# Half of the attention values reach the other half of the partitions by a permutation matmul, and the output matmuls run in another order

**Profile.** The page is one execution under the profiler, slowest core; times in us unless marked ns, Lnnn a source line. Parts: engine busy times, 40 slices in busy tenths (PEclk is TensorE's granted clock), DMA queues, the critical chain, the costliest instruction groups (busy, mean ns, idle before and its releaser), DMA issues. The chain is left out here.

```text
span 3170.7 us, 57568 instructions
## 1 busy us (share of the span) xinstructions
PE 2892.0 (91%) x22016; PEld 2427.7 (77%) x22016; DVE 2385.4 (75%) x5327; ACT 1093.8 (34%) x2433; POOL 1480.0 (47%) x1239
## 2 busy tenths in 40 slices
PE   6998998998986999999999958999999969999997
PEld 6877887887784888888888847777777757777776
DVE  5878878877874766766676668888888867888887
ACT  2333333434332222222222213333333324444443
POOL 6766666666664655555555523222222212333333
PEclk8999999999997999999999979999999989999999
DMA  3101101101103101100111021101111010111111
GB/s 110 45 19 44 37 19 39 37 21 37 38 11 92 43 24 44 48 28 26 43 48 29 20 64 49 44 27 40 44 44 44 30 49 23 56 44 54 56 44 53
DMA packets 131938, 132.16 MB, mean 42 GB/s; under 512 B 56016, under 2 KB 131664, under 8 KB 131664
## 3 DMA queue, kind: packets, MB, share of 16 engines
q1 hardware_dynamic: 131664, 128.48, 13.3%
HBM read 78.13 MB, written 50.33 MB: 41 GB/s over the span
## 5 line engine op out<-in xcount | busy, mean ns | idle before, releaser
L1339 POOL TENSOR_TENSOR l_prob<-l_prob,l_mx 128x512 f32<-128x512 f32 x192 | 200.6, 1045 | 733.7 <-DVE l_mx L1178 733.7
L680 POOL TENSOR_TENSOR l_hlo<-l_hf,l_hhi 128x576 fp32r<-128x576 f32 (+1 forms) x192 | 261.7, 1387 | 367.2 <-DVE l_hhi L477 255.6
L490 DVE TENSOR_TENSOR l_val<-l_ring,l_vec 64x384 f32<-64x384 f32 x512 | 284.5, 556 | 119.4 <-PE l_ring L281 109.1
L281 PE MATMUL l_ring<-whi,l_hlo 128*128 128x384 f32 x1152 | 264.2, 338 | 8.7 <-POOL l_hlo L680 8.7
L281 PE MATMUL l_ring<-whi,l_hhi 128*128 128x384 f32 x1152 | 270.0, 343 | 2.0 <-POOL wlo L79 2.0
L281 PE MATMUL l_ring<-wlo,l_hhi 128*128 128x384 f32 x1152 | 263.0, 337 | 0.0
L294 PE MATMUL l_ctx<-l_val,l_dt 128*64 128x385 f32 (+1 forms) x768 | 222.6, 593 | 41.3 <-DVE l_dt L634 35.6
L959 PE MATMUL l_ring<-l_hhi,whi 128*128 128x512 f32 x576 | 233.5, 405 | 19.9 <-DVE l_hlo L1158 19.9
L1103 ACT ACTIVATE l_prob<-l_prob 128x512 f32<-128x512 f32 x192 | 120.8, 629 | 350.9 <-POOL l_prob L1339 350.9
L959 PE MATMUL l_ring<-l_hlo,whi 128*128 128x512 f32 x576 | 229.2, 398 | 0.0
L959 PE MATMUL l_ring<-l_hhi,wlo 128*128 128x512 f32 x576 | 229.1, 398 | 0.0
(11 more groups left out here) (182 smaller groups left out, 6946.1 us busy)
## 6 DMA issues: line engine op xcount, KB each, us to landing
x<-l_za SPq DMA_DIRECT2D x24, 768.0 KB, 3.9
x<-l_zb SPq DMA_DIRECT2D x24, 768.0 KB, 3.5
l_xa<-x SPq DMA_DIRECT2D x32, 384.0 KB, 3.1
l_xb<-x SPq DMA_DIRECT2D x32, 384.0 KB, 3.2
l_xa<-x SPq DMA_DIRECT2D x16, 768.0 KB, 4.9
l_xb<-x SPq DMA_DIRECT2D x16, 768.0 KB, 6.1
out<-l_za SPq DMA_DIRECT2D x8, 768.0 KB, 3.5
out<-l_zb SPq DMA_DIRECT2D x8, 768.0 KB, 3.6
```

Of the source, the lines that this page charges most:

```text
L281: mm = nc.tensor.matmul(bank(k)[:, 0:D], hh[:, c, first:first + P], ww[:, c, :], start=(j == 0), stop=(j == len(terms) - 1))
L490: ins = nc.vector.tensor_tensor(out, bank(k)[half, 0:D], bias[half, :], ALU.add)
L680: nc.gpsimd.tensor_tensor(hlo[:, c, :], hf[:, c, :], hhi[:, c, :], ALU.subtract).then_inc(lo_done, 1)
L1339: nc.gpsimd.tensor_tensor(row, row, mx[:, c, ts, :].rearrange("p t h -> p (t h)").unsqueeze(2) .broadcast_to([P, 2 * HP, S]), ALU.subtract)\
```

**Starting point.**

- median of 3 runs: 3171.8 us (3170.3 to 3172.54)
- the profiled execution: its time, its span: 3172.54 us, 3170.7 us
- TensorE (PE) busy: 2892.0 us, 91% of the span
- VectorE (DVE) busy: 2385.4 us, 75%
- GpSimd (POOL), ScalarE (ACT) busy: 1480.0 us (47%), 1093.8 us (34%)
- mean granted TensorE clock: 0.965

**Task.**

```python
# layer 2 (with an output projection)
q, k = heads(x @ Wq.T), heads(x @ Wk.T)
v = heads(x @ Wv.T + bv)
a = softmax(q @ k.T * D**-0.5 + adj)          # a row whose scores are all 0 gives 0
y = (a @ v).reshape(B, N, D) @ Wo.T + bo
# layer 3 (masked, no output projection)
q, k, v = heads(x @ Wq + bq), heads(x @ Wk + bk), heads(x @ Wv + bv)
s = q @ k.T / sqrt(32) + beta * adj
y = softmax(where(adj > 0, s, -9e15)) @ v
```

**Modification.** In both `heads_pass` layers:

- VectorE still runs four instructions of 64x192 for each tile. The two pieces that stay in their half go to `val` as before. The two that change it go to a new SBUF tile `vside`, in the half in which they already are.
- A new constant `swap` (the identity rolled by 64) is the weight of one float32 matmul of 192 columns for each tile, which moves the halves of `vside` into a `pt` bank across (`sides` on TensorE).
- ScalarE copies the two halves from that bank to `val` (`sides` on ScalarE, two ACTIVATE of 64x192).
- The `pt` banks have a use more, so `rows_transposed` of chunk 2 waits for `side_evac` of tile 2, and `probs_transposed` of tile 0 for all four.
- The loop of `outputs` has the graph outside and the pair inside: the six matmuls of graph 2t, then the six of graph 2t+1.
- A fifth constant is loaded at the start of the program.

```diff
@@ rows_transposed
                     else:
-                        pe.wait_ge(pt_evac, count(2 * T * (n - 1)))
-                        if project:
-                            pe.wait_ge(olo_done, count(T * (n - 1)))
+                        pe.wait_ge(side_evac, count(T * n - 1))
@@ tensor engine
+            def sides(n, ts):
+                for t in ts:
+                    if project and t == 0:
+                        pe.wait_ge(olo_done, T * n)
+                    pe.wait_ge(v_evac, T * n + t + 1)
+                    if t >= 2:
+                        pe.wait_ge(side_evac, T * n + t - 1)
+                    nc.tensor.matmul(pt[t % 2][:, 0:PAIRS * HD], sh.swap[:, :],
+                                     vside[:, t % 2, :, :].rearrange("p m f -> p (m f)"),
+                                     start=True, stop=True).then_inc(side_done, 1)
@@ probs_transposed
+                if t == 0:
+                    pe.wait_ge(side_evac, T * (n + 1))
                 for half in range(2):
-                    pe.wait_ge(pt_evac, max(2 * (T * n + t) - 1 + half, 0))
-                    if project:
-                        pe.wait_ge(olo_done, T * n)
+                    if t:
+                        pe.wait_ge(pt_evac, 2 * (T * n + t) - 1 + half)
@@ outputs
-                pe.wait_ge(v_evac, T * (n + 1))
-                for m in range(PAIRS):
-                    for b in range(2):
-                        rows = slice(S * b, S * b + S)
+                for b in range(2):
+                    rows = slice(S * b, S * b + S)
+                    for m in range(PAIRS):
@@ tensor engine, body
-                values(n, range(2, 4))
+                for t in range(2):
+                    values(n, [t + 2])
+                    sides(n, [t])
                 if not last:
                     rows_transposed(n + 1, i + a, 1 - a, range(0, 2))
                 chunk_scores(n, 2)
+                sides(n, range(2, 4))
@@ scalar engine
+            def sides(n, ts):
+                for t in ts:
+                    act.wait_ge(side_done, T * n + t + 1)
+                    act.wait_ge(o_done, T * n)
+                    for p in range(2):
+                        half = slice(S * p, S * p + S)
+                        ins = nc.scalar.activation(val[half, 2 * t + 1 - p, :, p, 0:HD],
+                                                   pt[t % 2][half, 0:PAIRS * HD].rearrange("p (m f) -> p m f", f=HD), ACT.Copy)
+                    ins.then_inc(side_evac, 1)
@@ scalar engine, body
                 exponentials(n, range(0, 2))
+                sides(n, range(0, 2))
                 exponentials(n, range(2, 4))
                 if not last:
                     high_parts(n + 1, range(0, 2))
+                sides(n, range(2, 4))
@@ values_out on the vector engine
+                    dve.wait_ge(side_done, count(T * n + t - 1))
                     for b in range(2):
-                        rows = slice(S * b, S * b + S)
-                        for p in range(2):
-                            ins = nc.vector.tensor_tensor(val[S * p:S * p + S, 2 * t + b, :, p, 0:HD], src[rows, :, p, :],
-                                                          bias[rows, :, p, :], ALU.add)
+                        half = slice(S * b, S * b + S)
+                        nc.vector.tensor_tensor(vside[half, t % 2, :, :], src[half, :, 1 - b, :], bias[half, :, 1 - b, :],
+                                                ALU.add)
+                        ins = nc.vector.tensor_tensor(val[half, 2 * t + b, :, b, 0:HD], src[half, :, b, :],
+                                                      bias[half, :, b, :], ALU.add)
@@ constants
-    return eye, tri, sides, power
+    return eye, np.roll(eye, S, 0), tri, sides, power
```

More of the change, by code:

```diff
@@ L805, in heads_pass @@
         keys = sb("keys", [P, KC, GRAPHS, HP, S])
+        vside = sb("vside", [P, 2, PAIRS, HD])
         val = sb("val", [P, GRAPHS, PAIRS, 2, HO])
@@ L847, in heads_pass @@
         v_evac = sem("v_evac")
+        side_done = sem("side_done")
+        side_evac = sem("side_evac")
         s_done = sem("s_done")
@@ L1026, in results @@
                         pe.wait_ge(w_evac, T * n + t - 1)
-                    else:
-                        pe.wait_ge(olo_done, T * (n + 1))
-                    if t < 2 and not last:
+                    elif last:
+                        pe.wait_ge(olo_done, T * (n + 1))
+                    else:
                         pe.wait_ge(v_evac, T * (n + 1) + 3 + t)
@@ L1382, in shared @@
     sh.ident = sb("ident", [P, P])
+    sh.swap = sb("swap", [P, P])
     sh.tri = sb("tri", [P, 4, S])
@@ L1393, in shared @@
     sh.const_in = sem("const_in")
-    sh.const_count = 16 * 4
+    sh.const_count = 16 * 5
     with nc.Block() as block:
@@ L1397, in _ @@
         def _(sync):
-            for dst, src in zip((sh.ident, sh.tri, sh.sides, sh.power), consts):
+            for dst, src in zip((sh.ident, sh.swap, sh.tri, sh.sides, sh.power), consts):
                 sync.dma_start(dst[:], src).then_inc(sh.const_in, 16)
@@ L1434, in build @@
         early = ctx.enter_context(ExitStack())
-        sh = shared(nc, ctx, early, w, [a[f"const_{k}"] for k in ("eye", "tri", "sides", "power")])
+        sh = shared(nc, ctx, early, w, [a[f"const_{k}"] for k in ("eye", "swap", "tri", "sides", "power")])
         adj, adjt = blocks(a["adj"]), blocks(a["adjt"])
@@ L1460, in arrays @@
     out["adjt"] = np.ascontiguousarray(np.swapaxes(out["adj"], 1, 2))
-    for name, v in zip(("eye", "tri", "sides", "power"), constants()):
+    for name, v in zip(("eye", "swap", "tri", "sides", "power"), constants()):
         out[f"const_{name}"] = v
```

**Outcome.** The kernel now needs 1.8% more time.

| | before | after |
|---|---|---|
| median | 3171.7 us | 3230.65 us (3228.64 to 3231.81, 4 runs) |
| ratio to before | | 1.0185, 95% interval 1.0168 to 1.0203 |
| a group of layer 2, of layer 3 | 43.81, 33.75 us | 44.70, 36.73 us |

The change makes the kernel 59 us slower; 3250 was forecast, in a range of 3190 to 3270. The profiled execution took 3232.92 us. The window of layer 2 in the earlier trace rows held the end of a group that was 1.5 us longer than its neighbours (45.32 us), and so came out 0.9 us too long.

The account below looks back on a forecast made before the run. TensorE, busy for 91% of the span, was taken as the bound. Output order 54.4, permutation 18.0 (layer 3) and 3.8 (layer 2), constant 0.4 made 77 us on 3172.5: 3250 us, range 3190 to 3270.

Parts of the forecast that it names:

- Output order: `outputs` in both layers: twelve instructions of one half together leave the other idle; 1.7 us a group, 54.4 us in all.
- burst of 24: 24 output instructions in a row on TensorE, 0.92 us before; forecast 0.55 us longer.
- burst of 48: Two rows of 24 output instructions back to back at a group's end; forecast about 2.8 us instead of 1.63.
- two side by side in opposite halves: TensorE matmuls of 64 weight columns, halves in turn: four instructions take 0.82 us, two of 128 columns 0.81.
- rival B: `outputs`: engine looks past 24 queued instructions, or one matmul's two instructions pair up; order doesn't matter, 3195 us; chance 0.31.
- The permutation in layer 3: Mid-group: transposes of chunk 2 wait for ScalarE's copies, the queries for the late low part; 1.2 us a group, 18 us.
- ScalarE's pair of copies: ScalarE's two 64x192 copies for each tile from the `pt` bank to `val`; taken as 0.55 us a pair.
- The high parts of chunks 0 and 1: ScalarE, layer 3: exponentials of chunk 1 wait behind tile 1's copies, delaying high parts by 0.4 us, in time for VectorE.
- The permutation in layer 2: Mid-group: `results` of tile 0 1.75 us late, mostly absorbed by the 1.30 us wait; 0.25 us a group, 3.8 us.
- VectorE's writes ... nothing gained, nothing lost: VectorE's four 64x192 value writes a tile, 339 to 364 ns whether or not they change half; no effect on time.
- Rival D: VectorE's value writes mid-group: crossing halves costs more than shown, or compact `vside` is cheap; with rival B 3150 us; chance 0.03.
- the fifth constant: Program start: one more issue on SyncE's queue ahead of the first rows TensorE waits for; 0.4 us.

Follow-up runs that it names:

- experiment 2: Kernel before with only the new order of the output matmuls (graph outside, pair inside), without the permutation; 3215.41 us, ratio 1.014.
- experiment 1: Changed kernel with the old order of the output matmuls (pair outside, graph inside), permutation kept; 3186.43 us against 3171.2 of before (1.0047).
- experiment 8: Kernel of experiment 1 with VectorE's four writes of a tile going vside lower half, vside upper, val lower, val upper; 3200.84 us, ratio 1.0098.
- experiment 7: Kernel before with the four value writes of a tile ordered destination half outside, source half inside; 3169.23 us against 3169.7 (0.9999).

**Why the prediction came out as it did.**

**Output order, right in kind, 10 us too large.** 54.4 us were forecast and 44.2 measured (experiment 2). The burst of 24 was right (0.52 us more for 0.55). The term that was mis-sized is the burst of 48: it was counted twice 0.55 and is 0.86 (2.49 for 1.63), and in layer 3 the next scores start beside the last outputs. Both come from the three instructions that pass at every change of half, of which the forecast counted only the change inside a burst. The reading of the earlier trace rows, two side by side in opposite halves, held; rival B, an engine that looks past 24 instructions, is refuted. The Trainium skill, "TensorE: Matmul & The Clock Gate", Part 3, says that matmuls start and end in program order. The trace of the kernel after differs from this: a scores instruction starts at 2970.45, and three output instructions that stand ahead of it in the program start behind it, the first at 2970.50. In the bursts counted here no more than three instructions were passed.

**The permutation in layer 3, too small.** 1.2 us a group were forecast and 1.60 measured (35.35 for 33.75, experiment 1). The chain was the forecast one: the seventh instruction of the queries starts behind the late low part, 1.49 us later in the group than before, for 1.2 forecast. ScalarE's pair of copies takes 0.67 us and not 0.55, twice in that chain, which is most of the difference. The high parts of chunks 0 and 1 were delayed by more than forecast too, but ScalarE was waiting for TensorE behind them, so that miss cost nothing. The forecast's 2879.35 for the end of the last high part holds 0.15 us that it doesn't account for (2878.6 + 0.60 = 2879.2).

**The permutation in layer 2, wrong in sign.** 0.25 us a group were forecast and -0.60 measured (43.21 for 43.81). The step that failed is "VectorE's writes ... nothing gained, nothing lost", read from durations in the earlier trace rows. The durations were right and unchanged; what fell is the distance between starts. Without it (experiment 8) layer 2 is at +0.21, close to the 0.25. Rival D looked at the right place, VectorE's chain, and named the wrong cause: neither the crossing of halves in one write nor the compact tile makes the difference, but whether the write before it reads and writes the same halves.

**The sum.** 77 us were forecast: 54.4 + 18.0 + 3.8 + 0.4. Measured: order 44.2; permutation 15.2, which is about 15 x 1.60 = 24 in layer 3 less 15 x 0.60 = 9 in layer 2. The total was 18 us too large: about 10 from the order and 13 from layer 2, less 6 from layer 3. That a group of layer 3 came out at +2.98 us where +2.9 was forecast is luck, two misses that cancel. No run measured the 0.4 us of the fifth constant by itself.

**What to carry to other kernels.**

Matmuls of 64 weight columns run in pairs only when the other half's instructions are within a few places in the queue: keep the halves in turn, or in runs of four instructions at most. Before costing a new producer and its wait, add what stands behind it in each queue; here half of the permutation's price in layer 3 was such waiting, and moving the permutation of two tiles behind the first queries took it away. And read the distance between starts, not the duration alone: reordering eight writes so that neighbours use the same halves made this kernel 0.34% faster, which the whole change did not.

**What the runs showed of the hardware.**

- TensorE, float32, 64 weight columns: at a change of half the next three instructions of the other half start beside three of the last four of the busy one; the first passes three that still wait. 12, 13, 15 and 21 steps for 24 instructions in runs of 2, 4, 6 and 12, at about 0.058 us a step.
- VectorE, 64 partitions, 192 elements from PSUM: the next write starts after 0.26 to 0.28 us when it reads and writes the same halves as the one before, else after 0.35 to 0.37 (up to 0.39 where a wait for the next tile's values stands between them), with durations of 0.34 to 0.36 us in either case. The same destination half alone (experiment 7) or another tensor (experiment 8) doesn't do it. The same source half alone doesn't either: in the old order the first two writes of a tile read the lower half, the next two the upper, and all spacings are long. Why it is so no run shows.
